# Biases copied into PSUM instead of multiplied in, a fourth gather fetched by single rows, and 16 rows in each of 12 blocks from ScalarE

**Profile.** How to read it: one execution, slowest core, us unless ns; L and a number is a source line. 1 busy time by engine, 2 the same in 40 slices (tenths; PEclk the granted TensorE clock), 3 DMA queues, 4 the chain that set the end, 5 groups by cost and what they waited for, 6 DMA issues and landing times.

```text
span 140.0 us, 8895 instructions
## 1 busy us (share of the span) xinstructions
PE 112.3 (80%) x3712; PEld 97.0 (69%) x3712; DVE 62.1 (44%) x344; ACT 16.3 (12%) x82; POOL 95.9 (68%) x105
## 2 busy tenths in 40 slices
PE   0000096299999998989999998899999999999892
PEld 0000094188898897878788977777898979788772
DVE  1511206011638372817283727263646373636361
ACT  0000050002020202020202020202020202020201
POOL 0777877778777787777877778777787777877100
PEclk9999999856999999999999999999999999999999
DMA  0889789521111111111111111111111111111000
GB/s 6 197 295 391 217 268 374 152 26 15 20 19 21 22 20 19 13 17 20 22 19 23 17 19 20 15 16 18 22 19 20 16 18 22 20 21 17 9 5 7
DMA packets 7510, 8.67 MB, mean 62 GB/s; under 512 B 3327, under 2 KB 5584, under 8 KB 7469
## 3 DMA queue, kind: packets, MB, share of 16 engines
q10 hardware_dynamic: 3049, 6.23, 13.4%
q0 software_dynamic: 3232, 1.71, 10.5%
q1 hardware_dynamic: 1188, 0.15, 0.8%
HBM read 8.08 MB, written 0.00 MB: 58 GB/s over the span
## 4 chain that ended last, share of the span: by engine, by line
PE 75%; DMA 10%; ACTq 9%; issue 4%; DVE 1%; ACT 0%; DVEq 0%
PE ps L343 37%; PE ps L361 21%; DMA w_sb<-w 9%; PE ps L375 7%; PE ps L351 4%; ACTq L178 3%; PE ps L368 3%; ACTq L427 2%; DMA slot<-slots 2%; ACTq L172 1%; PE ps_row L395 1%; PE ps_row L392 1%; PE ps_row L389 1%; ACTq L423 0%; PE ps L382 0%
## 5 line engine op out<-in xcount | busy, mean ns | idle before, releaser
L201 POOL DMA_INDIRECT quad_rows<-table,row_id x93 | 88.0, 946 | 28.4 <-issue 28.4
L343 PE MATMUL ps<-w_sb,x_t 128*32 128x128 f32 (+1 forms) x1792 | 66.6, 283 | 19.0 <-DVE x_t L257 17.4
L343 PEld LDWEIGHTS ps<-w_sb,x_t 128*32 128x32 f32 (+1 forms) x1792 | 51.0, 113 | 24.2 <-issue 23.5
L361 PE MATMUL ps<-w_sb,h_t 128*32 128x128 f32 x1024 | 33.9, 278 | 5.2 <-DMA w_sb<-w 4.3
L361 PEld LDWEIGHTS ps<-w_sb,h_t 128*32 128x32 f32 x1024 | 29.2, 111 | 7.5 <-DMA w_sb<-w 4.8
L299 DVE TENSOR_SCALAR r<-ps 128x128 f32<-128x128 f32 x32 | 8.7, 272 | 25.9 <-PE ps L343 25.9
L257 DVE STREAM_TRANSPOSE x_t<-quad_rows 128x32 f32<-128x32 f32 x96 | 15.8, 188 | 7.6 <-DMA quad_rows<-table,row_id 6.6
L451 ACT ACTIVATE s_sq<-ps 32x32 f32<-32x32 f32 x16 | 3.0, 187 | 82.0 <-PE ps L382 82.0
L375 PE MATMUL ps<-w_sb,h_t 128*32 128x64 f32 x512 | 11.5, 228 | 0.7 <-DVE h_t L315 0.5
L320 DVE SCALAR_TENSOR_TENSOR r<-ps,out_weight 128x64 f32<-128x64 f32 x16 | 3.6, 224 | 18.9 <-PE ps L375 17.9
L201 POOL DMA_INDIRECT pair_rows<-table,row_id x8 | 7.7, 962 | 5.5 <-DVE row_id L233 3.4
(11 more groups left out here) (36 smaller groups left out, 50.4 us busy)
## 6 DMA issues: line engine op xcount, KB each, us to landing
quad_rows<-table SPq DMA_DIRECT2D x288, 0.1 KB
w_sb<-w ACTq DMA_DIRECT2D x7, 512.0 KB, 8.5
w_sb<-w ACTq DMA_DIRECT2D x2, 1024.0 KB
quad_rows<-table ACTq DMA_DIRECT2D x96, 0.1 KB
quad_rows<-table,row_id POOLq DMA_INDIRECT x93, 3.3
w_sb<-w ACTq DMA_DIRECT2D x1, 312.0 KB
pair_rows<-table,row_id POOLq DMA_INDIRECT x8, 5.8
slot<-slots SPq DMA_DIRECT2D x1, 87.0 KB, 2.4
```

Source lines behind the costliest of these rows:

```text
L201: pool.indirect_dma_start(out=dst, out_offset=None, in_=table, in_offset=bass.IndirectOffsetOnAxis(ap=row_id[:, at:at + 1], axis=0),).then ...
L343: mm = nc.tensor.matmul(in_quarter(l0_out[n % 2][half], j), x_t[0:rows_, k, cols[n]], quarter(w0_sb[0:rows_, k, :], j)[:, some], start=(i ...
L361: mm = nc.tensor.matmul(in_quarter(l1_out, j), h1_t[:, n, c, :], quarter(w1_sb[:, c, :], j), start=False, stop=(c == M1 - 1), skip_group_c ...
```

**Timings so far.**

| | before |
|---|---|
| time, median of 3 runs | 142.11 us (141.32 to 142.8) |
| profiled execution, its time | 141.93 us |
| its span in the trace | 140.0 us |
| PE (matmul) busy | 112.3 us, 80% |
| DVE (VectorE) busy | 62.1 us, 44% |
| ACT (ScalarE) busy | 16.3 us, 12% |
| POOL (GpSimd) busy | 95.9 us, 68% |
| PE granted clock, mean | 0.975 of full speed |

**Task.**

```python
emb = emb_tables[f_idx, x_sparse]              # 512 x 26 x 32
lin = lin_tables[f_idx, x_sparse]
linear_logit = lin.sum(axis=1)
s = emb.sum(axis=1)
fm_logit = 0.5 * ((s * s).sum(axis=-1) - (emb * emb).sum(axis=(1, 2)))
h = jnp.concatenate([emb.reshape(emb.shape[0], F * D), x_dense], axis=1)
h = jax.nn.relu(h @ W0 + b0)                   # 845 -> 1024
h = jax.nn.relu(h @ W1 + b1)                   # -> 512
h = jax.nn.relu(h @ W2 + b2)                   # -> 256
dnn_logit = (h @ Wout + bout)[:, 0]
return jax.nn.sigmoid(linear_logit + fm_logit + dnn_logit)
```

**Patch.** The bias matmuls of layers two and three are gone. At the start `open_sums` writes zeros into both PSUM outputs with `start=True`; after that VectorE copies a spread bias into the PSUM output before each block's matmuls, which add to it. The sums of the linear part (`finish_part`) come after the last layer's dot product, and `logits` of a block one block later on TensorE. Four quad tiles instead of three are fetched by single rows: SyncE fetches rows 0 to 79 of each with loads of 32, 32 and 16 addresses, ScalarE 16 rows behind its work of each of blocks 0 to 11, with one load of 16 addresses; it fetches none ahead of the loads of `w1` and `w2` any more. The biases and the output weights come in one DMA.

```diff
 BLOCKS = 16
 RING = 4
 QUARTERS = P // BLOCK
-BY_ROW = ((4, 7), (4, 11), (4, 15))
-LOADED = 8
+BY_ROW = ((4, 5), (4, 9), (4, 13), (4, 15))
+LOADED = 32
 BATCHES = len(BY_ROW) * P // LOADED
-ACT_WEIGHTS = range(16, 18)
-ACT_SINGLE = [range(18 + n, 19 + n) for n in range(10)]
-SP_BATCHES = (range(0, 16), range(28, 48))
+SP_ROWS = [(unit * P + a, n) for unit in range(4) for a, n in ((0, 32), (32, 32), (64, 16))]
+ACT_ROWS = {n: (n // 3 * P + 80 + n % 3 * 16, 16) for n in range(12)}
 def gather_order():
...
         part = sb("part", [P, BLOCKS])
         pair_part = sb("pair_part", [P, PAIRS])
         emb_sum = sb("emb_sum", [P, BATCH])
-        bias_row = sb("bias_row", [1, H2 + H3])
-        one_row = sb("one_row", [1, BLOCK])
-        out_weight = sb("out_weight", [P, H3 // QUARTERS])
+        spread = sb("spread", [P, (H3 + H2 + H3) // QUARTERS])
+        zero_row = sb("zero_row", [1, P])
         r1 = sb("r1", [P, BLOCKS, H1 // QUARTERS])
         r2 = sb("r2", [P, BLOCKS, H2 // QUARTERS])
         h1_t = sb("h1_t", [P, BLOCKS, M1, BLOCK])
...
         l0_out = [[ps1[:, 2 * n + half, 0, 0:P] for half in range(2)] for n in range(2)]
         l1_out = ps2[:, 0, 0, 0:H2 // QUARTERS]
         l2_out = ps2[:, 1, 0, 0:H3 // QUARTERS]
+        out_weight = spread[:, 0:H3 // QUARTERS]
+        l1_bias = spread[:, H3 // QUARTERS:(H3 + H2) // QUARTERS]
+        l2_bias = spread[:, (H3 + H2) // QUARTERS:]
         s_out = ps3[0:BLOCK, 0, 0:D]
         row_out = ps_row[0:1, 0:BLOCK]
         cols = [slice(b * BLOCK, (b + 1) * BLOCK) for b in range(BLOCKS)]
...
         table_bytes = table.rearrange("a b -> (a b)").bitcast(U8)
-        def fetch_rows(queue, engine, batches):
+        def fetch_rows(queue, engine, first, count):
+            batch, at = divmod(first, LOADED)
             queue.wait_ge(first_bytes_ready, 1)
-            for batch in batches:
-                _, at = nc.values_load_multi_w_load_instructions(
-                    first_byte[batch:batch + 1, :], engines=[engine], min_val=0, max_val=(rows - 1) * ROW_BYTES,
-                    skip_runtime_bounds_check_because="VectorE has clamped these rows into the table")
-                for single, byte in enumerate(at, batch * LOADED):
-                    unit, p = divmod(single, P)
-                    q, b = BY_ROW[unit]
-                    queue.dma_start(quad_rows[p:p + 1, q, b, :].bitcast(U8),
-                                    table_bytes[bass.ds(byte, ROW_BYTES)].rearrange("(a b) -> a b", a=1)
-                                    ).then_inc(row_landed[unit], 16)
+            _, bytes_ = nc.values_load_multi_w_load_instructions(
+                first_byte[batch:batch + 1, at:at + count], engines=[engine], min_val=0,
+                max_val=(rows - 1) * ROW_BYTES,
+                skip_runtime_bounds_check_because="VectorE has clamped these rows into the table")
+            for single, byte in enumerate(bytes_, first):
+                unit, p = divmod(single, P)
+                q, b = BY_ROW[unit]
+                queue.dma_start(quad_rows[p:p + 1, q, b, :].bitcast(U8),
+                                table_bytes[bass.ds(byte, ROW_BYTES)].rearrange("(a b) -> a b", a=1)
+                                ).then_inc(row_landed[unit], 16)
         @block.sync
         def _(sp):
             sp.dma_start(slot[:, :, 0:FIRST], slots[:, :, 0:FIRST]).then_inc(slot_loaded[0], 16)
             sp.dma_start(single_slot[:], single_slots).then_inc(single_slot_loaded, 16)
             sp.dma_start(slot[:, :, FIRST:GATHERS], slots[:, :, FIRST:GATHERS]).then_inc(slot_loaded[1], 16)
-            for batches in SP_BATCHES:
-                fetch_rows(sp, mybir.EngineType.SP, batches)
+            for first, count in SP_ROWS:
+                fetch_rows(sp, mybir.EngineType.SP, first, count)
             whole = out.rearrange("(a b) -> a b", a=1)
             last = (BLOCKS - 1) * BLOCK
...
                                            ).then_inc(first_bytes_ready, 1)
             row_ids(1, slice(FIRST, GATHERS))
             nc.vector.memset(s_sq[:], 0.0).then_inc(zeroed, 1)
-            nc.vector.memset(one_row[:], 1.0).then_inc(one_set, 1)
             def turn_quads(n, quads):
                 for q in quads:
...
                                         ).then_inc(x_ready[n], 1)
             def sum_block(n):
-                half, pair = n % 2, n // 2
-                rows_ = slice(half * PAIR, (half + 1) * PAIR)
                 dve.wait_ge(x_ready[n], SLICES)
                 nc.vector.tensor_reduce(emb_sum[:, cols[n]],
                                         x_t[:, 0:QUADS, cols[n]].rearrange("p q b -> p b q"),
...
                 dve.wait_ge(emb_step, n + 1)
                 nc.vector.tensor_tensor(emb_sum[0:PAIR, cols[n]], emb_sum[0:PAIR, cols[n]],
                                         x_t[0:PAIR, TAIL_SLICE, cols[n]], ALU.add).then_inc(emb_ready, 1)
+
+            def finish_part(n):
+                half, pair = n % 2, n // 2
+                rows_ = slice(half * PAIR, (half + 1) * PAIR)
                 dve.wait_ge(lin_ready, n + 1)
                 dve.wait_ge(squares_ready, n + 1)
                 nc.vector.scalar_tensor_tensor(part[:, n:n + 1], quad_sq[:, n:n + 1], -0.5, quad_lin[:, n:n + 1],
...
             turn_pair(0)
             turn_quads(0, range(QUADS))
-            dve.wait_ge(out_weight_loaded, 16)
+            dve.wait_ge(spread_loaded, 16)
+            dve.wait_ge(opened, 2)
+            nc.vector.tensor_copy(l1_out, l1_bias).then_inc(l1_biased, 1)
+            nc.vector.tensor_copy(l2_out, l2_bias).then_inc(l2_biased, 1)
             for n in range(BLOCKS):
                 more = n + 1 < BLOCKS
                 for part_ in range(2):
...
                 nc.vector.transpose(h2_t[:, n], r2[:, n, :].rearrange("p (c i) -> p c i", i=BLOCK)
                                     ).then_inc(h2_t_ready, 1)
                 if more:
+                    nc.vector.tensor_copy(l1_out, l1_bias).then_inc(l1_biased, 1)
                     turn_quads(n + 1, [2])
                 dve.wait_ge(l2_done, n + 1)
-                nc.vector.scalar_tensor_tensor(r3[:, n, :], l2_out, 0.0, out_weight[:], ALU.max, ALU.mult,
+                nc.vector.scalar_tensor_tensor(r3[:, n, :], l2_out, 0.0, out_weight, ALU.max, ALU.mult,
                                                accum_out=dnn[:, n:n + 1]).then_inc(dnn_ready, 1)
+                if more:
+                    dve.wait_ge(dnn_ready, n + 1)
+                    nc.vector.tensor_copy(l2_out, l2_bias).then_inc(l2_biased, 1)
+                finish_part(n)
                 if more:
                     turn_quads(n + 1, [3, 4, 5])
...
                         if i == SLICES - 1:
                             mm.then_inc(l0_done, 1)
-            def l1_bias(n):
-                for j in range(QUARTERS):
-                    nc.tensor.matmul(in_quarter(l1_out, j), one_row[:], quarter(bias_row[:, 0:H2], j),
-                                     start=True, stop=False, skip_group_check=True)
+            def open_sums():
+
+                pe.wait_ge(zero_row_set, 1)
+                for out_ in (l1_out, l2_out):
+                    width = out_.shape[1]
+                    for j in range(QUARTERS):
+                        mm = nc.tensor.matmul(out_[j * BLOCK:(j + 1) * BLOCK, :], zero_row[:, 0:BLOCK],
+                                              zero_row[:, 0:width], start=True, stop=False, skip_group_check=True)
+                    mm.then_inc(opened, 1)
             def l1_all(n):
+                pe.wait_ge(l1_biased, n + 1)
                 for c in range(M1):
                     if c % (M1 // 2) == 0:
                         if n == 0:
...
                 mm.then_inc(l1_done, 1)
             def l2_all(n):
-                for j in range(QUARTERS):
-                    nc.tensor.matmul(in_quarter(l2_out, j), one_row[:], quarter(bias_row[:, H2:], j),
-                                     start=True, stop=False, skip_group_check=True)
+                pe.wait_ge(l2_biased, n + 1)
                 if n == 0:
                     pe.wait_ge(w2_loaded, 16)
                 pe.wait_ge(h2_t_ready, n + 1)
...
                 nc.tensor.matmul(row_out, dnn[:, n:n + 1], col[:, SEL:SEL + BLOCK],
                                  start=False, stop=True, skip_group_check=True).then_inc(logit_done, 1)
+            open_sums()
             pe.wait_ge(dense_loaded, 16)
             pe.wait_ge(col_loaded, 16)
             pe.wait_ge(weight_set, 1)
-            pe.wait_ge(one_set, 1)
-            pe.wait_ge(bias_loaded, 16)
             l0_slices(0, range(SLICES))
             for n in range(BLOCKS):
                 more = n + 1 < BLOCKS
-                l1_bias(n)
                 if more:
                     l0_slices(n + 1, [0])
                 l1_all(n)
                 if more:
                     l0_slices(n + 1, [1, 2])
+                if n > 0:
+                    logits(n - 1)
```

(47 more changed lines are left out.)

**Effect.** New time over old: 1.018, so slower.

The changed kernel takes 144.63 us (median of 4 runs, 144.12 to 145.14) against 142.46 us (141.32 to 144.11) for the kernel before on the same chip: a ratio of 1.018, 95% interval 1.009 to 1.027. 140.5 us was forecast, with a range of 139.3 to 142.7; the kernel is slower. The profiled execution took 145.14 us, its span is 143.3 us.

A forecast was written before the change was run, and what follows sets the result against it. TensorE's blocks and GpSimd's gathers were taken to run side by side, with the last gather and block 15's chain setting the end. An earlier first maximum gained 1.9 us, sums cost 0.4 us: minus 1.5 us, 140.5 us, between 139.3 and 142.7.

The forecast's parts named there:

- The gather stream ends one place earlier, at 127.8 us: GpSimd's gathers, one every 1.25 us: the last starts at 127.8 us and lands near 130.7 us, before 129.07 and 131.81.
- SyncE ends near 120 us, with loads unchanged at 0.9 us: SyncE's single rows: 320 rows at 0.325 us and 12 loads at some 0.9 us end near 120 us.
- the border at 1.6 us for a load of 32: SyncE's loads of addresses: up to about 1.6 us for a load of 32, SyncE stays ahead of the gathers.
- a load that grows with its addresses: Address loads, strongest way to a slower kernel: at 0.1 us per address; slower by over 1% got chance 0.16.
- The 148 us given there for SyncE's end: SyncE's list of rows: it ends near 148 us if a load takes 0.1 us for each address.
- the 158 us for the kernel: Whole kernel: it takes about 158 us if loads cost 0.1 us for each address.
- The bias matmuls' 9 us make TensorE early, so that only the last slices are left when the last gather lands: TensorE: removing some 9 us of bias matmuls leaves only the last layer-one slices; with the earlier gather, 1.9 us gained.
- 131.7 was forecast: Block 15's first maximum: it comes at 131.7 us instead of 133.6 us.
- The sums behind the last dot product cost 0.4 us: Final chain: the linear part's sums, three small VectorE instructions after the last dot product, give about 0.4 us back.
- ScalarE's 16 rows take 6.6 us of a block and just keep pace: ScalarE's fetching: 16 rows and their load take 6.6 us per block, below the 7.8 us of 6.25 gathers.
- A last chain of about 6.8 us: Block 15's first maximum to the end: the chain before, 133.62 to 140.0 us, plus about 0.4 us of sums.

**Why the prediction was wrong.**

The main cause of the slower kernel is that the change set two new limits side by side, and either one alone holds the last block. The first is SyncE's list of single rows, which ended at 132.9 us in place of 130.3; VectorE waited 2.24 us for it. The second is that the blocks themselves arrive late: VectorE, with the copy and the sums ahead of the turning of the next block's tiles, made last blocks of 6.8 us, too long to catch up with what late gathers had cost in the middle of the run. Two edits of the changed kernel, alone and together, show the two limits, as ratios to the kernel before:

| | VectorE's order as changed | tiles turned first |
|---|---|---|
| all of SyncE's rows | 1.018 | 1.018 |
| 32 of SyncE's rows left out | 1.019 | 0.9895 |

Taken away singly, neither gives anything; together they give 2.8%. VectorE's order is not the only way out of the second limit: with the 32 rows of SyncE and all of ScalarE's rows left out, and that order kept, the ratio was 0.995, and block 15's first maximum came at 132.14 us, against 132.13 us with the tiles turned first and 134.72 us with neither.

- **The gather stream ends one place earlier, at 127.8 us.** Right: the last gather began at 127.81 us, before at 129.07 us. It did not set the end any more.
- **SyncE ends near 120 us, with loads unchanged at 0.9 us.** This step failed. The row was sized well (0.325 us, in the trace about 0.33 us), and the loads were not: one of 8 addresses takes 0.80 us, one of 16 1.20 us, one of 32 2.12 us. Eight loads of 32 and four of 16 come to about 22 us, where 12 times 0.9 us is 11 us. The last row left SyncE at 132.9 us, not 120, and VectorE waited 2.24 us for it. The prediction had put the border at 1.6 us for a load of 32, and named a load that grows with its addresses as the strongest way to a slower kernel. That is what happened, at 0.056 us for each address and not the 0.1 us supposed there, and 2.12 us is beyond the border. The 148 us given there for SyncE's end does not come out of its own terms: 320 rows at 0.325 us, eight loads of 3.2 us and four of 1.6 us behind 5.1 us give about 141 us, and the 158 us for the kernel rests on it. The Trainium skill (DMA: Bandwidth & Descriptors, "Latency and other measured facts") gives such a load a floor of about 600 ns. The shortest load of 8 in any run, 0.72 us, lies above that; no run here shows the floor itself.
- **The bias matmuls' 9 us make TensorE early, so that only the last slices are left when the last gather lands.** This step failed too. It read the time of the removed matmuls and not who would be waited for next. With the fetching of rows put back and the bias part alone kept, the kernel took 1.0075 of the time before; the first maximum of the last block came at 133.54 us, before at 133.62 us. PE busy time fell, but TensorE now waited about 0.7 us in most blocks for tiles that VectorE turned only after the bias copy and the sums; its blocks in the middle still took less, 6.87 us against 7.12 us in the mean. The 1.3 us won by block 11 was gone at block 12, where TensorE paused 0.56 us without a wait that the trace shows. From 117 us on VectorE waited 2.1 us for gathers, so an earlier TensorE would have gained little there, as the prediction had it. The last chain was 0.7 us longer. With SyncE's list shortened the last blocks took 6.8 us, and 6.26 and 6.16 us with these tiles turned first as well. Nor were only the last slices ever left: VectorE turns the last three tiles together, behind the dot product of the block before, so TensorE had three slices (1.52 us) to do from then on wherever SyncE's rows were in time, and the earliest first maximum of block 15 was at 132.13 us, where 131.7 was forecast.
- **The sums behind the last dot product cost 0.4 us.** Right: from the dot product to the sigmoid 1.02 us in place of 0.54, so 0.48 us.
- **ScalarE's 16 rows take 6.6 us of a block and just keep pace.** Right in time: ScalarE was done at 116 us and waited for by nobody at the end. What was not seen is that these rows can go with slower transfers of the gathers. From issue to landing a gather took 3.3 us before and 4.1 us in the changed kernel (medians; 5.4 us at 90 to 100 us); with SyncE's list 32 rows shorter the median was 5.4 us, and with ScalarE's rows left out besides 2.9 us, and the kernel went from 144.06 to 141.27 us. The Trainium skill (DMA: Bandwidth & Descriptors, "Issuing engines are not separate DMA queues") says that transfers started by ScalarE, SyncE and GpSimd run on the same 16 DMA engines and interleave. The longer landings beside ScalarE's rows fit that; on which DMA engines the transfers met, no run here shows. Two runs stay unexplained: with all of ScalarE's rows, but loads of 8 addresses, the landings were 3.0 us, and with the rows fetched as in the change beside the old bias matmuls, in a kernel of 190.56 us, 3.1 us.
- **A last chain of about 6.8 us.** It was 7.7 us. After the wait for SyncE's rows TensorE's granted clock was 0.54, almost all of it at the lower of its two levels (1.2 and 2.4 GHz), and then 0.74, and layer two of the last block took 2.61 us in place of 1.96. The sums behind the dot product, 0.48 us, are the other large part. With SyncE's list shortened the clock stayed at 1.00 there, layer two took 1.96 us, and the last chain 7.1 us.

Left open: how the 2.2 us of the whole change divide between the two limits, as each hides the other; why gathers land later in some runs than in others; and what all of SyncE's rows cost without ScalarE's. A version with all rows in which both limits are taken away was not tried.

**What to carry to other kernels.**

When work is taken from the busiest engine, look for the engine that hands it its next operands, and where in that engine's order the handing over stands: here 0.6 us of copies and sums ahead of three transposes made blocks of 6.8 us, though each had 16 matmul records fewer; without them there a block took 6.2 us. A list of small transfers that must be through before the last block is a clock of its own; sum it as rows and loads, with the load at the new size, and leave it slack. And when an experiment that takes one limit away shows nothing, take a second one away with it before calling the first harmless.

**What the runs showed of the hardware.**

- A load of addresses into registers costs about 0.34 us and 0.056 us for each address: 0.80, 1.20 and 2.12 us for 8, 16 and 32. For one address that is 0.10, 0.075 and 0.066 us, so three quarters of what a load of 32 saves on each address is had at 16.
- ScalarE's queue is one line for its activations and its transfers: with 16 rows to issue first it stood idle for 6.4 us ahead of its squares, and where another engine needed them in the same block the kernel took 190.56 us.
- A wait of 1.8 us in TensorE, after one of 0.7 us, was followed by a granted clock of 0.54; one of 2.96 us by 0.58 and then 0.50. After a wait of 0.7 us alone it stayed at 1.00. Late operands at the end of the run were so paid twice.
